# Root steps a turn apart in the dense pass, eight buffers for head rows, and a last pass filled ahead

**Trace summary.** One profiled execution on the slowest core, in us unless ns is written; L12 is line 12 of the kernel. 1 busy time (PEld: TensorE's weight loads), 2 busy tenths in 40 slices (PEclk: granted clock), 3 DMA queues, 4 the chain that ended last, 5 costly groups with the idle time before them and its releaser, 6 DMA issues. The chain is left out here.

```text
span 4532.0 us, 86398 instructions
## 1 busy us (share of the span) xinstructions
PE 4013.2 (89%) x18429; PEld 2745.9 (61%) x18429; DVE 3738.0 (82%) x12286; ACT 2678.3 (59%) x6395; POOL 2697.0 (60%) x3572
## 2 busy tenths in 40 slices
PE   6888788799888888888389997999989999999998
PEld 5777677577566666665155555666655555555554
DVE  6888888799666669999799996777758999999998
ACT  3777677789777756666345550000017777777776
POOL 6777777677544455554376646666635555555554
PEclk8899999899899999999699998999999999999999
DMA  6999555467799957777689977888855555555553
GB/s 144 181 183 193 177 180 186 164 198 208 234 286 284 286 170 218 220 216 211 159 237 261 252 197 210 239 240 239 240 180 158 163 159 163 159 163 161 162 161 121
DMA packets 739343, 902.23 MB, mean 199 GB/s; under 512 B 139399, under 2 KB 555142, under 8 KB 739052
## 3 DMA queue, kind: packets, MB, share of 16 engines
q1 hardware_dynamic: 612844, 661.10, 50.1%
q0 software_dynamic: 126208, 238.14, 20.5%
HBM read 633.79 MB, written 389.09 MB: 226 GB/s over the span
## 5 line engine op out<-in xcount | busy, mean ns | idle before, releaser
L2405 PE MATMUL o_pRZ<-whhT,o_x3T 128*128 128x512 f32 x1564 | 736.7, 593 | 0.0
L2370 ACT ACTIVATE o_xg<-gi_bias 128x1536 f32<-128x1536 f32 x196 | 287.5, 1468 | 627.8 <-PEq L190 627.8
L2322 POOL DMA_INDIRECT o_xg<-E,node_i x391 | 491.5, 1257 | 146.5 <-issue 107.7
L756 PE MATMUL d_pH<-W1x,d_x1T 128*128 128x256 f32 x1564 | 428.5, 406 | 0.0
L674 ACT ACTIVATE d_x<-d_v,d_nm,d_rs 128x256 f32<-128x256 f32 x782 | 404.7, 590 | 31.4 <-DVE d_nm L535 31.3
L2410 PE MATMUL o_pN<-whhT,o_x3T 128*128 128x256 f32 x1564 | 402.4, 380 | 0.0
L2405 PEld LDWEIGHTS o_pRZ<-whhT,o_x3T 128*128 128x128 f32 x1564 | 282.3, 191 | 197.8 <-issue 187.6
L2180 PE MATMUL gi_pRZ<-wihT,gi_aT 128*128 128x512 f32 x792 | 373.8, 594 | 0.0
L2410 PEld LDWEIGHTS o_pN<-whhT,o_x3T 128*128 128x128 f32 x1564 | 266.5, 190 | 149.7 <-issue 129.5
L1042 POOL DMA_INDIRECT sum_Xd<-in_x,dst_i x198 | 187.1, 945 | 228.3 <-DVE sum_st L1151 209.4
L756 PEld LDWEIGHTS d_pH<-W1x,d_x1T 128*128 128x128 f32 x1564 | 289.1, 206 | 53.0 <-issue 6.0
(11 more groups left out here) (399 smaller groups left out, 11638.8 us busy)
## 6 DMA issues: line engine op xcount, KB each, us to landing
E<-gi_gi SPq DMA_DIRECT2D x198, 384.0 KB, 3.6
X<-d_x SPq DMA_DIRECT2D x195, 260.0 KB, 3.5
d_x<-in_x SPq DMA_DIRECT2D x195, 256.0 KB
X<-d_x SPq DMA_DIRECT2D x195, 256.0 KB
o_xg<-X SPq DMA_DIRECT2D x195, 256.0 KB, 4.9
out<-o_out SPq DMA_DIRECT2D x195, 256.0 KB, 3.0
X<-heads_x SPq DMA_DIRECT2D x198, 130.0 KB
X<-att_x SPq DMA_DIRECT2D x198, 130.0 KB
```

Of the source, the lines that this page charges most:

```text
L756: last = nc.tensor.matmul(pH[i.slot % 2][0:R, j, :], lhs("x1T", i, j, k), g["W1x"][:, k, 0:D], start=False, stop=(k == KC - 1))
L2322: nc.gpsimd.indirect_dma_start(out=xg[i.slot][0:R, j, :], out_offset=None, in_=rows4[:, :], in_offset=bass.IndirectOffsetOnAxis(ap=g["node ...
L2370: nc.scalar.activation(xg[i.slot][0:R, 0:G, D:4 * D], g["gi_bias"][0:R, :].unsqueeze(1).to_broadcast([R, G, 3 * D]), ACT.Copy)\
L2405: nc.tensor.matmul(pRZ[2 * s + j][0:R, :], lhs(i, j, k), g["whhT"][:, k, 0:2 * D], start=(k == 0), stop=(k == KC - 1))
```

**Timings so far.**

| | us |
|---|---|
| median of 3 runs | 4537.62 (4535.51 to 4543.35) |
| profiled execution, its own time | 4533.82 |
| its span | 4532.0 |
| first 905 us (preparation and dense): busy PE / DVE / ACT / POOL | 722.72 / 720.04 / 616.52 / 652.07 |
| 1300 to 1400 us (sum pass): busy PE / DVE / ACT / POOL | 83.68 / 63.61 / 73.36 / 42.24 |
| the same: share of the DMA engines, rate | 0.92, 284 GB/s |
| first and last head row copy in the sum pass | 1198.4, 1615.0 |
| last bias add of the inputs pass, first product of the last pass | 3356.7, 3372.38 |

**Task.**

```python
x = _layernorm(x + segment_sum(mask * w[:, None] * (x @ W_eff.T)[src], dst) + b)      # L0
h = (x @ W0.T).reshape(n, 8, 32)                                                      # L1: attention with self loops
x = _layernorm(x + elu(segment_sum(alpha[:, :, None] * h[src], dst) + b0))
x = _layernorm(x + segment_sum(alpha2[:, None] * (x @ W.T)[src], dst))                # L2
gi = segment_sum(x[src] + rel[etype], dst) @ w_ih.T + b_ih                            # L3: GRU cell
gh = x @ w_hh.T + b_hh
r, z = sigmoid(gi_r + gh_r), sigmoid(gi_z + gh_z)
n = tanh(gi_n + r * gh_n)
x = _layernorm(x + (1 - z) * n + z * x)
```

**Change tried.** Three edits. In `dense` the shift stands at the end of VectorE's turn, and GpSimd's products one turn after its variances. In `edge_sum` there are eight `hd` buffers. The first eight pairs of `node_gru` are loaded and filled with the bias during `edge_inputs`, for which the buffers `xg` and two kinds of semaphores are allocated earlier.

```diff
@@ -181,6 +181,7 @@
             return [es.enter_context(nc.semaphore(f"{name}{s}")) for s in range(QUEUES)]
 
         row_put, row_in = queue_sems("row_put"), queue_sems("row_in")
+        x3_in, filled = queue_sems("x3_in"), es.enter_context(nc.semaphore("node_filled"))
         node_in = [queue_sems(f"node_row{g}_") for g in range(2)]
         ends_queue = [es.enter_context(nc.semaphore(f"ends_queue{s}")) for s in range(2)]
         state = locals()
@@ -549,18 +550,6 @@
                     nc.vector.tensor_tensor(part("v0", i), part("x", i),
                                             g["b0e_r"][0:R, :].unsqueeze(1).to_broadcast([R, G, D]), ALU.add)\
                         .then_inc(V.sem, 1)
-                if j := joint(now, 5):
-
-                    s = j.slot % 2
-                    dve.wait_ge(*RO.at(j, "e2"))
-                    if old := j.back(2):
-                        first, second = Item(RING, PAIRS + 1, old.round, old.slot * B + 3), \
-                            Item(RING, PAIRS + 1, old.round, old.slot * B - 7)
-                        if first.fixed:
-                            first, second = last_of(old, 0), last_of(old, 1)
-                        dve.wait_ge(*(A.at(second, "rh") if second else A.at(first, "x1")))
-                    nc.vector.tensor_scalar(flat(rs[s][:, :, :, :]).bitcast(I32), flat(ve[s][:, :, :, :]).bitcast(I32),
-                                            -0.5, float(0x5f3759df), ALU.mult, ALU.add).then_inc(RV.sem, 1)
                 if i := now.back(11):
                     dve.wait_ge(*V.at(i, "u"))
                     if old := i.back(8):
@@ -575,6 +564,18 @@
                     moments(i, 0)
                 if i := now.back(11):
                     moments(i, 1)
+                if j := joint(now, 5):
+
+                    s = j.slot % 2
+                    dve.wait_ge(*RO.at(j, "e2"))
+                    if old := j.back(2):
+                        first, second = Item(RING, PAIRS + 1, old.round, old.slot * B + 3), \
+                            Item(RING, PAIRS + 1, old.round, old.slot * B - 7)
+                        if first.fixed:
+                            first, second = last_of(old, 0), last_of(old, 1)
+                        dve.wait_ge(*(A.at(second, "rh") if second else A.at(first, "x1")))
+                    nc.vector.tensor_scalar(flat(rs[s][:, :, :, :]).bitcast(I32), flat(ve[s][:, :, :, :]).bitcast(I32),
+                                            -0.5, float(0x5f3759df), ALU.mult, ALU.add).then_inc(RV.sem, 1)
             turns.run(dve, turn)
 
             last = Item(RING, PAIRS + 1, 0, PAIRS)
@@ -626,7 +627,7 @@
                     for k, (l, scale, shift) in enumerate(((0, 1.0, EPS), (1, 1.0, EPS), (1, 1.0 + EPS, EPS * EPS))):
                         nc.gpsimd.tensor_scalar(ve[s][:, k, :, :].rearrange("p b g -> p (b g)"), var(l), scale, shift,
                                                 ALU.mult, ALU.add).then_inc(RO.sem, 1)
-                if j := joint(now, 5):
+                if j := joint(now, 6):
                     s = j.slot % 2
                     v, r = flat(ve[s][:, :, :, :]), flat(rs[s][:, :, :, :])
                     a, b = flat(y[:, :, :, :]), flat(w[:, :, :, :])
@@ -981,7 +982,7 @@
 
         m, Xd, x1 = tiles("m", [P, D]), tiles("Xd", [P, D]), tiles("x1", [P, D])
         dc, eq = tiles("dc", [P, P], I32), tiles("eq", [P, P])
-        v, hd = tiles("v", [P, D], count=4), tiles("hd", [P, D], count=4)
+        v, hd = tiles("v", [P, D], count=4), tiles("hd", [P, D])
         XT = tiles("XT", [P, KC, P], count=2)
         AB = 6
         attr = tiles("attr", [P, AB, EDIM], count=3)
@@ -1023,7 +1024,7 @@
                             .then_inc(x1_out[i.slot], 16)
                     if i := now.back(11):
                         sp.wait_ge(*A.at(i, "h"))
-                        sp.dma_start(g["HE"][i.number * P:(i.number + 1) * P, :], hd[i.slot % 4][:, :])\
+                        sp.dma_start(g["HE"][i.number * P:(i.number + 1) * P, :], hd[i.slot][:, :])\
                             .then_inc(h_out[i.slot], 16)
                 turns.unrolled(turn)
                 for s in slots:
@@ -1079,9 +1080,9 @@
                     if i := now.back(10):
                         s = i.slot
                         act.wait_ge(*M.at(i, "h"))
-                        if old := i.back(4):
+                        if old := i.back(RING):
                             act.wait_ge(h_out[old.slot], old.dma())
-                        nc.scalar.activation(hd[s % 4][:, :], pH[s % 2][:, 0:D], ACT.Copy).then_inc(A.sem, 1)
+                        nc.scalar.activation(hd[s][:, :], pH[s % 2][:, 0:D], ACT.Copy).then_inc(A.sem, 1)
                         nc.scalar.activation(g["asd"][:, i.number // GroupSoftmax.G, :, i.number % GroupSoftmax.G], pH[s % 2][:, D:D + 2 * HEADS], ACT.Copy)\
                             .then_inc(A.sem, 1)
                 turns.unrolled(turn)
@@ -2053,7 +2054,8 @@
 def edge_inputs(nc, g):
 
     sb, ps, sm, NB, N = (g[n] for n in ("sb", "ps", "sm", "NB", "N"))
-    RING = 8
+    RING, ROWS = 8, 100
+    xg = g["xg"] = [sb(f"o_xg{s}", [P, 2, 4 * D]) for s in range(RING)]
     with ExitStack() as c:
         slots = range(RING)
         turns = Turns(RING, NB, 8)
@@ -2089,6 +2091,10 @@
                         sp.wait_ge(*V.at(i, "n"))
                         a = g["E4"][i.number * P:(i.number + 1) * P, D:4 * D]
                         sp.dma_start(a, gi[i.slot][:, :]).then_inc(gi_out[i.slot], 16)
+                    if ROWS // 2 <= now.number < ROWS // 2 + RING:
+                        n = now.number - ROWS // 2
+                        a = g["X3"][n * 2 * P:(n + 1) * 2 * P, 0:D].rearrange("(p g) d -> p g d", g=2)
+                        sp.dma_start(xg[n][:, :, 0:D], a).then_inc(g["x3_in"][n], 16)
                 turns.unrolled(turn)
                 for s in slots:
                     sp.wait_ge(gi_out[s], 16 * len(range(s, NB, RING)))
@@ -2109,6 +2115,13 @@
                         fetch(i, Xs[i.slot][:, :], g["X3"], "src3_i", src_in)
                         fetch(i, Xr[i.slot][:, :], g["rel"], "rel_i", rel_in)
                 turns.unrolled(turn)
+
+            @block.scalar
+            def _(act):
+
+                for n in range(RING):
+                    nc.scalar.activation(xg[n][:, :, D:4 * D], g["gi_bias"][:, :].unsqueeze(1).to_broadcast([P, 2, 3 * D]),
+                                         ACT.Copy).then_inc(g["filled"], 1)
 
             @block.vector
             def _(dve):
@@ -2191,17 +2204,18 @@
     with ExitStack() as c:
         turns = Turns(RING, PAIRS + 1, 9, even=PAIRS)
         slots = range(RING)
-        x3_in, out_done = ([sm(f"{n}{s}", c) for s in slots] for n in ("x3_in", "out_done"))
+        x3_in, out_done = g["x3_in"], [sm(f"out_done{s}", c) for s in slots]
+        F = Steps(g["filled"], "pf:0")
         row_in = g["node_in"]
         rows4 = g["E4"]
         V = Steps(sm("node_vec", c), "rz0:5 d:6 rz1:5 w:6 nm:7 v:6 q:5 st:6 q2:5 ag:6")
         O = Steps(sm("node_pool", c), "e:7 r:7")
-        A = Steps(sm("node_act", c), "n:6 x3T:3 out:8 th:5 pf:0")
+        A = Steps(sm("node_act", c), "n:6 x3T:3 out:8 th:5")
         M = Steps(sm("node_mat", c), "t:3 g0:4 g1:4")
 
         t = {n: [sb(f"o_{n}{s}", [P, 2, D], F32, c) for s in range(places)]
              for places, names in ((4, ("v", "out")), (2, ("x3T", "q", "n", "d"))) for n in names}
-        xg = [sb(f"o_xg{s}", [P, 2, 4 * D], F32, c) for s in range(RING)]
+        xg = g["xg"]
         rz = [sb(f"o_rz{s}", [P, 2, 2 * D], F32, c) for s in range(2)]
         st = [sb(f"o_st{s}", [P, 2, 6], F32, c) for s in slots]
         mv = [sb(f"o_mv{s}", [P, 2, 2], F32, c) for s in slots]
@@ -2232,10 +2246,9 @@
         @block.sync
         def _(sp):
             def turn(now):
-                if i := now.back(0):
+                if (i := now.back(0)) and (old := i.back(RING)):
                     R, G = size(i)
-                    if old := i.back(RING):
-                        sp.wait_ge(*V.at(old, "v"))
+                    sp.wait_ge(*V.at(old, "v"))
                     sp.dma_start(part("x3", i), rows_of(g["X3"][0:N, 0:D], i)).then_inc(x3_in[i.slot], 16)
                 if i := now.back(9):
                     sp.wait_ge(*A.at(i, "out"))
@@ -2316,7 +2329,7 @@
 
                     R, G = size(i)
                     pool.wait_ge(x3_in[i.slot], i.dma())
-                    pool.wait_ge(*A.at(i, "pf"))
+                    pool.wait_ge(*F.at(i, "pf"))
                     for j in range(G):
                         nc.gpsimd.nop(nofuse=True)
                         nc.gpsimd.indirect_dma_start(
@@ -2362,14 +2375,13 @@
                     act.wait_ge(*V.at(i, "rz1"))
                     nc.scalar.activation(rz[i.slot % 2][0:R, 0:G, :], rz[i.slot % 2][0:R, 0:G, :], ACT.Tanh, scale=0.5)\
                         .then_inc(A.sem, 1)
-                if i := now.back(0):
```

(6 more changed lines are left out.)

**Estimate beforehand.** GpSimd was taken to set the dense pass's pace, with transfer engines 0.92 busy in the sum pass. 4537.6 - 38 (dense) - 7 (sum) - 4 (last) + 1 (inputs) = 4490 us; likeliest 4495, range 4465 to 4525.

**Outcome.** The kernel now needs 1.1% less time.

| | before | after |
|---|---|---|
| median, us | 4540.28 (4535.51 to 4543.35, 4 runs) | 4489.85 (4485.84 to 4493.16, 4 runs) |
| ratio, 95% interval | | 0.9889 (0.9872 to 0.9907) |
| profiled execution, its own time / span | 4533.82 / 4532.0 | 4485.84 / 4484.1 |
| first instruction on message rows, behind the dense pass | 920.3 | 875.2 |
| sum pass, first to last head row copy | 1198.4 to 1615.0 (416.6) | 1153.0 to 1570.5 (417.5) |

The kernel is 50 us faster by the medians; the two profiled executions lie 48.0 us apart. Reading the offset between the two traces at each border tells where: 45.1 us are gained by the end of the dense pass, 44.5 at the end of the sum pass, 44.0 at the start and at the end of the inputs pass, and 47.5 at the first gate product of the last pass. The dense pass gave nearly all, the last pass 3.5 us, the sum pass nothing.

The account below looks back on a forecast made before the run.

Parts of the forecast that it names:

- The mechanism of the dense pass: Dense pass: GpSimd sets the pace; VectorE stands 128.2 us until GpSimd has written the variances, ScalarE and TensorE wait for VectorE.
- The dense term, 38 us: Dense pass: 18.4 us of GpSimd's shift wait and 40 us of lengthened products go, gathers give back 20: 38 us less.
- The stall of VectorE moves to the mean terms and shrinks: Dense pass: VectorE's 128.2 us wait for GpSimd's variances moves to the mean terms and gets smaller; no new size given.
- The sum pass, 7 us: Sum pass: eight buffers remove ScalarE's 82.7 us wait for old head row stores, mostly returning as late loads: 7 us less.
- The last pass, 4 us: Start of the last pass: with rows and bias there beforehand, the first gather starts at once: 4 us less.
- the 1 us that was allowed: Inputs pass: eight added loads and fills cost about 1 us, ScalarE being idle there.
- The sum, 4490 us: Whole kernel: 4537.6 - 38 - 7 - 4 + 1 = 4490 us, with 4495 us named likeliest.
- The strongest way to the other side: Dense pass: mean terms due too soon cost VectorE and ScalarE 0.8 us more per group, giving 4567 us; slower: 0.06.

**Why the prediction was right, and where it was not.**

*The mechanism of the dense pass: right.* The prediction held that GpSimd sets the pace of the dense pass, although VectorE had more busy time, because VectorE stood 128 us waiting for GpSimd's variances and GpSimd hardly waited for anyone. GpSimd's waits for other engines were 41.7 of 830 us before and 27.6 of 785 after, and its rows lost 45.0 us where the pass lost 45.1. The direct test is another: with four more of its operations taken out of each group (one correction of the root instead of two) the pass lost a further 63.5 us, of 65 that they take. TensorE's mean granted clock in the pass read 0.93 before and 0.98 after; this is no rival, as neither trace has a wait of GpSimd for TensorE there.

*The main cause.* The two edits in the dense pass, alone, took the kernel from 4539.19 to 4493.44 us, 45.7 of the 50 us. They work in two ways. GpSimd no longer stands for VectorE's shift (18.4 to 3.7 us of waits in the pass), as it issues two row transfers in between. And fewer of its products fall beside those operations of VectorE that read two tensors in SBUF, which stretched a product from 0.23 to between 0.55 and 0.71 us: three of the ten products of a group were hit before, and these three lost 47.1 us in the pass. Moving only the shift left the wait at 17.5 us and still gained 19 us (4520.12); moving only the products took the wait away, left two of them stretched, and gained 35 us (4503.91). Only with both moved are both causes gone: 18 products of the whole pass start beside such an operation, where 144 did. The two gains alone add to more than the 45.7 us of both, as only with both moved do the variances run beside those operations as well (272 ns each, 201 with either edit alone).

The Trainium skill, page "SBUF — State Buffer", section "Who interferes with whom", states that a VectorE instruction with two SBUF inputs contends with a GpSimd instruction that reads SBUF, and that one with at most one SBUF input does not, outside the two-port modes. The trace agrees: products that start inside L541, with one input in PSUM, took 0.22 and 0.23 us; those inside L549 and L568, with two in SBUF, 0.55 to 0.71. No run moved an operand alone from one memory to the other; the experiments moved the products in time.

*The dense term, 38 us: 7 too low, with two parts mis-sized.* It was a sum of 18.4 us for the wait, 40 us for the products "up to 0.8 us in each of 50 groups", and 20 us handed back by row transfers. The wait gave 14.7. The 40 us were meant for two products, the first and the last; these gave 16.4 and 14.3, as the first is still hit in some groups (350 ns in the mean). A third, the last but one, was not counted and gave 16.4 too (547 to 211 ns): 47.1 in all. The row transfers took back 6.4 us, not 20, and 10.4 us came back where the prediction had not looked: the variances now run beside VectorE's two-input operation (201 to 272 ns each, 147 of them). Handed back were 16.8 us in all.

*"The stall of VectorE moves to the mean terms and shrinks": right.* 128.2 us in front of the shift became 3.5 there and 90.0 in front of the mean terms.

*The sum pass, 7 us: wrong.* The step that failed is that eight buffers would win back part of ScalarE's wait, 7 us, from a pass whose transfer engines were "at 0.92 busy". Nothing was to be had: the pass took 416.6 us before and 417.5 after. ScalarE's wait of 82.7 us for old stores is gone from the list, and VectorE now waits for loads. The waits of the sum pass after the change:

```profile
DVE sum_eq L1147 <- DMA sum_dc<-in_dst_cols: 105.0, 127, 2.7
...
ACT sum_m L1059 <- DMA sum_m<-MSG: 10.6, 16, 1.3
```

With each block's head rows stored a second time the pass grew by 89 us of 417.5 up to the last copy, and by 95 up to the last store, while the share still read 0.91. So the pass is bound on the side of the transfers, and more buffers leave that as it is. Whether by their bytes (21% more, 88 us) or by SyncE's issuing (one more of 0.48 us for each of 198 blocks, 95 us) this run does not tell: SyncE issued without a pause in this pass. The Trainium skill, page "Perfetto Trace Analysis", section "Identifying the Most-Contended Engine", warns that occupancy is misleading for the DMA engines, since there are 16 of them. This case agrees so far that the share of 0.91 alone could not say what bound the pass.

*The last pass, 4 us: right, slightly high.* The first gather was issued 8.9 us after the last bias add of the pass before it (3356.68 to 3365.61) and is now issued 5.7 us after it (3312.66 to 3318.33), 3.3 us less; the first gate product comes 3.5 us sooner. The prefetch cost the inputs pass nothing that shows: 596.0 us from first to last bias add both times, for the 1 us that was allowed.

*The sum, 4490 us: close by luck.* The profiled executions lie 48.0 us apart and 48 were forecast, but the dense pass gave 7 us more than its term and the sum pass 8 less. The prediction named 4495 us as likeliest; 4489.85 was measured.

*The strongest way to the other side* had VectorE and ScalarE losing 0.8 us a group in front of the mean terms, and the kernel slower by it. They do stand there, 90.0 and 94.4 us, and the pass is 45.1 us shorter all the same: VectorE's wait only moved there from the shift.

**What to carry to other kernels.**

Find the engine that the others wait for and that itself waits for nothing, even when its busy share (here 614 of 830 us in the dense pass, against 686 of VectorE) is not the highest. Test it by taking work from it: the stage must shrink by as much. Then its rows, busy time and waits, subtracted line by line, tell what a change was made of. When one instruction of a kind has a median three times its minimum, look in the timeline at what ran beside it: moving it, with no work removed, can be worth as much as taking a wait away. A wait for a buffer in a pass that is bound by its transfers is only where the queue shows; more buffers move it to another line. Before the transfer engines are called full, look whether the engine that issues the transfers has a gap left, and change the bytes and the number of issues one at a time.

**What the runs showed of the hardware.**

- A GpSimd product of 24 columns that started beside a VectorE operation of 512 columns with both inputs in SBUF ended 0.07 to 0.10 us after it in the group shown (0.71, 0.57 and 0.55 us against 0.22 to 0.23 free). Over the pass it was 0.55 to 0.71 us for 144 products against 0.21 to 0.24 for 347. VectorE's side was hardly longer, 0.68 to 0.71 us.
- Indirect row transfers issued by GpSimd were lengthened by the same operations: 1.25 us in the mean for the 116 that started inside one, 0.97 for the other 263.
- SyncE took 0.43 to 0.45 us for a plain transfer issued right behind another, with 0.04 to 0.05 us between them, and 0.33 us for one issued after a pause (at 2801.90 us in the inputs pass).
- The 16 transfer engines read 0.91 to 0.93 busy, at 276 to 293 GB/s, in a pass in which SyncE issued without a pause. With 21% more bytes and one issue more for each block it took 21% longer up to the last copy.
